# Per-chunk turns, a smaller first weight pack, one product for two query tiles, and a reordered GpSimd sum in a retention and attention kernel

## The chip, the cores and the metric
The kernel runs on the 8 cores of one Trainium2 chip, each of which computes its own share of the batch without talking to the others. The metric is the device time in microseconds of the slowest core. TensorE (PE) multiplies matrices, VectorE (DVE), ScalarE (ACT) and GpSimd (POOL) do elementwise work, and SyncE (SP) issues most of the transfers.

## What is computed
The input is 32 sequences of 256 tokens with 128 features. First come two layers of multi-scale retention (8 heads of width 16), each with a feed-forward part of width 512, then a norm of the sum with the input, then attention with 32 heads of width 4, and per-expert feed-forward parts with a last norm. Cut to what matters here:

```python
for i in range(2):                       # retention layers
    Y = _msr(_layernorm(X, ln1_w[i], ln1_b[i]), Wq[i], Wk[i], Wv[i],
             gn_w[i], gn_b[i], W_G[i], W_O[i], D, sc, sin, cos) + X
    h = _layernorm(Y, ln2_w[i], ln2_b[i])
    h = gelu(h @ ffn_w1[i] + ffn_b1[i])
    X = h @ ffn_w2[i] + ffn_b2[i] + Y
x = _layernorm(x + X)
# then _L0_ffn_ref: norm, q, k, v, softmax(q k / 2) v @ wo + x, gelu expert, norm
```

The residual of the feed-forward part is Y plus the bias ffn_b2. Where the kernel turns a tile, it transposes it on TensorE, so that features stand on the partitions.

## The kernel before
Each core has four sequences, in two units of 512 tokens. A unit is a tile of 128 partitions by 4 chunks by 128 features. The retention layers of both units are interleaved in one list of pieces, written out by hand in `order()` from the constants `BEHIND` and `EARLY`. Every engine walks the same list and issues its own instructions of each piece, in that order, so an instruction that waits holds up all behind it on its engine. Semaphores tie the engines together.

A norm in a layer is made of these steps. VectorE takes the statistics (lines 170 and 175). GpSimd adds eps and raises to the power of -0.5 (lines 182 and 184, `inverse_root`). VectorE applies it, one tensor_scalar per chunk (line 190, `normalise`), and counts a semaphore once, after the last chunk. TensorE waits for that count and transposes four chunks into one bank (line 488, `turn`). ScalarE then scales the bank and writes hT (line 794 for the first norm, 827 for the second, 839 ahead of attention). From hT come the products with wqk (line 506), w1 (line 564) or the attention's projections (line 585). The first norm of a layer is APPLY_1 and TURN_1, the second APPLY_2 and TURN_2. ScalarE loads its function tables ahead of use through `call_table` (line 788).

In the piece ROOT_2 GpSimd computes the root of the second norm and then, with no wait between, resb = res + b2 over 128x512 elements (line 957). VectorE needs resb only at the end of w2 (line 1115). In the last layer GpSimd also adds x1 to resb (line 962). Between APPLY_2 of one unit and TURN_2 stand pieces of the other unit, such as the root of y (lines 1090 and 1092), its turn on TensorE (line 551), Z (lines 1098 and 1101) and O (line 493).

Weights come in four packs, issued by SyncE one behind the other after and between the two input tiles: x of unit 0, first, x of unit 1, second, third, fourth. The first pack holds the identity, the norm columns and wqk of both layers (4 x 2 x 128 columns). VectorE's first work on it is a cast of the identity to bf16 (line 1204), which stands in its queue between the first statistics and the first application. The product wv of the second pack gets its mean removed at line 1196 ahead of the first rotation (lines 1048 to 1052).

The attention runs in 37 slots, 32 of which start a tile of scores. Each takes scores once to get row maxima (lines 626 and 1131) and, four slots later, again with the maximum subtracted (lines 644 and 875), and multiplies with v (line 662). For every pair of query tiles there is one of 16 "maxima": `turn_max` writes q of two tiles by a product with the identity, one matmul of 256 columns per tile (line 602), and adds the transposed negative maxima (line 607); ScalarE stores the bank as q_less (line 867). The ends of the program (experts, last norm, stores) are left as they are.

## Time and profile before

| | us |
|---|---|
| median of 3 runs | 279.72 (279.56 to 279.82) |
| profiled execution | 279.27 |
| its span, slowest core (core 5) | 277.5 |
| fastest core (core 4) | 272.5 |
| PE busy | 241.8 (87%) |
| DVE busy | 182.5 (66%) |
| ACT busy | 134.6 (49%) |
| POOL busy | 72.9 (26%) |

Retention runs from the start to about 140 us, the attention's slots to about 255 us, and the experts to the end. A busy share is a mean over stages with different limits, so what a change is worth has to be read at its place: who waits there, and for whom. A bracket such as [2.10 <-DVE xh L190] behind a row says that the engine stood idle for 2.10 us ahead of it, and that VectorE's write of xh at line 190 ended that. The clock row is the share of full speed that TensorE was granted, in tenths.

### The profile page before, as it was taken

What the parts mean: (1) busy time and instruction counts of PE and PEld (TensorE: products, weight loads), DVE (VectorE), ACT (ScalarE), POOL (GpSimd) and SP (SyncE); (2) the same over time, 40 slices, a digit from 0 to 9 for tenths busy, and PEclk for the clock granted to TensorE, in tenths of its full rate; (3) what the DMA queues carried; (4) which work ended last, traced back from release to release, by engine and by line L of the source; (5) the groups of instructions that cost most, each with busy time, mean ns of one, the idle gap of its engine ahead of it and who ended that gap; (6) DMA issues with size and microseconds to landing.
All of it is one profiled execution on the core that took longest, in us unless ns stands there. A gap on an engine that the chain in (4) does not pass through costs nothing.

```text
span 277.5 us, 5350 instructions; the slowest of 8 cores (272.5 to 277.5 us)
## 1 busy us (share of the span) xinstructions
PE 241.8 (87%) x2100; PEld 136.1 (49%) x2100; DVE 182.5 (66%) x399; ACT 134.6 (49%) x246; POOL 72.9 (26%) x124
## 2 busy tenths in 40 slices
PE   0699797878989899599998998999999999999990
PEld 0357566463745677366654343443433444432690
DVE  1678856454197753845255889999899899910235
ACT  2133031513243030443724157997899699776820
POOL 6103923031011940332560311221113111110003
PEclk9999997795999975779999999999999999999998
DMA  6940000000000000000053331000000000000002
GB/s 142 289 177 1 2 2 0 0 2 0 0 1 0 2 2 0 1 1 2 0 143 87 103 96 31 0 4 2 2 0 4 2 2 0 2 2 0 0 2 76
DMA packets 5160, 8.22 MB, mean 30 GB/s; under 512 B 912, under 2 KB 4240, under 8 KB 5008
## 3 DMA queue, kind: packets, MB, share of 16 engines
q1 hardware_dynamic: 4736, 7.56, 9.6%
q10 hardware_dynamic: 400, 0.33, 0.5%
q8 instruction: 17, 0.28, 0.5%
q14 instruction: 7, 0.06, 0.1%
HBM read 4.21 MB, written 0.52 MB: 17 GB/s over the span
## 4 chain that ended last, share of the span: by engine, by line
PE 71%; DVE 16%; ACT 3%; issue 3%; POOL 3%; DMA 2%; POOLq 0%; DVEq 0%; SPq 0%; ACTq 0%
PE bank L662 11%; PE bank L644 11%; PE bank L506 6%; PE bank L484 5%; PE bank L456 4%; PE bank L493 4%; PE bank L564 4%; DVE xh L190 4%; PE bank L571 3%; PE bank L704 3%; PE bank L626 3%; PE bank L488 3%; PE bank L467 3%; DMA pack<-first 2%; PE bank L602 2%
## 5 line engine op out<-in xcount | busy, mean ns | idle before, releaser
L1131 DVE TENSOR_REDUCE mx<-bank 128x2 f32<-128x512 f32 x128 | 81.4, 685 | 7.9 <-PE bank L626 7.0
L875 ACT ACTIVATE prob_a<-bank 128x512 f32<-128x512 f32 x128 | 71.5, 597 | 18.7 <-PE bank L644 15.8
L626 PE MATMUL bank<-k_rows,q_rows 32*128 32x256 bf16 x256 | 42.3, 272 | 0.3 <-issue 0.3
L662 PE MATMUL bank<-prob_a,v_ones 128*32 128x256 f32 x512 | 40.7, 391 | 0.5 <-ACT prob_a L875 0.5
L644 PE MATMUL bank<-q_less,k_rows 32*128 32x256 bf16 x256 | 39.8, 271 | 0.9 <-DVE mx L1131 0.9
L644 PEld LDWEIGHTS bank<-q_less,k_rows 32*128 32x128 bf16 x256 | 12.5, 92 | 36.2 <-ACT prob_a L875 20.2
L987 POOL CAST m_part<-mx 128x16 bf16<-128x16 f32 x16 | 4.0, 253 | 69.4 <-DVE mx L1131 69.4
L818 ACT ACTIVATE rot_a<-bank 128x512 f32<-128x512 f32 x4 | 2.4, 597 | 37.1 <-PE bank L477 37.1
L488 PE MATMUL bank<-pack,xh 128*128 128x128 f32 x40 | 7.7, 325 | 13.9 <-DVE xh L190 13.7
L564 PE MATMUL bank<-hT,pack 128*128 128x512 f32 x32 | 18.7, 739 | 0.9 <-ACT hT L827 0.9
L506 PE MATMUL bank<-hT,pack 128*128 128x512 f32 x32 | 17.4, 684 | 1.6 <-ACT hT L794 1.6
L456 PE MATMUL bank<-q_own,k_rot 32*128 32x256 f32 x128 | 17.0, 422 | 1.7 <-DVE scratch L1084 1.1
L626 PEld LDWEIGHTS bank<-k_rows,q_rows 32*128 32x128 bf16 x256 | 14.7, 92 | 6.4 <-DVE mx L1131 4.0
L182 POOL TENSOR_TENSOR var<-mv,eps 128x4 f32<-128x4 f32 x10 | 2.0, 200 | 59.1 <-DVE mv L175 59.1
L832 ACT ACTIVATE scratch<-bank,pack 128x512 f32<-128x512 f32 x16 | 11.0, 687 | 12.9 <-PE bank L564 12.8
L662 PEld LDWEIGHTS bank<-prob_a,v_ones 128*32 128x32 f32 x512 | 10.2, 108 | 14.2 <-issue 9.3
L571 PE MATMUL bank<-pack,scratch 128*128 128x128 f32 x128 | 16.0, 277 | 0.2
L571 PEld LDWEIGHTS bank<-pack,scratch 128*128 128x128 f32 x128 | 15.2, 192 | 1.6 <-issue 1.0
L190 DVE TENSOR_SCALAR xh<-res,mv,rstd 128x128 f32<-128x128 f32 x24 | 11.4, 534 | 6.0 <-POOL rstd L184 6.0
L493 PEld LDWEIGHTS bank<-pack,hT 128*128 128x128 f32 x80 | 12.2, 226 | 5.5 <-issue 3.7
L484 PE MATMUL bank<-zeros 128*128 128x512 f32 x28 | 14.9, 630 | 0.0
L493 PE MATMUL bank<-pack,hT 128*128 128x128 f32 x80 | 13.3, 320 | 1.1 <-DVE hT L1101 1.1
(130 smaller groups left out, 406.1 us busy)
## 6 DMA issues: line engine op xcount, KB each, us to landing
q_rows<-part_a SPq DMA_DIRECT2D x24, 64.0 KB, 2.0
pack<-third SPq DMA_DIRECT2D x1, 1286.0 KB, 13.8
k_rows<-part_a SPq DMA_DIRECT2D x19, 64.0 KB, 2.0
pack<-second SPq DMA_DIRECT2D x1, 901.0 KB, 10.6
pack<-fourth SPq DMA_DIRECT2D x1, 835.0 KB, 15.3
pack<-first SPq DMA_DIRECT2D x1, 580.0 KB, 5.9
x<-x SPq DMA_DIRECT2D x2, 256.0 KB, 5.3
k_rows<-part_a ACTq DMA_DIRECT2D x5, 64.0 KB, 2.1
```

Source lines behind the costliest of these rows:

```text
L190: last = nc.vector.tensor_scalar(dst[:, c], src[:, c], mv[:, c, 0:1], rstd[:, c:c + 1], ALU.subtract, ALU.mult)
L456: m = nc.tensor.matmul(out, k_rot[u][rows_of(g), t0:t0 + P], q_own[u][rows_of(g), s, :, c * P:(c + 1) * P], start=True, stop=True)
L484: nc.tensor.matmul(unread[:], zeros[:, 0:P], zeros[:], start=True, stop=True)
L493: t = nc.tensor.matmul(chunk(dst, c), chunk(src, c), weights, start=True, stop=True)
L506: m = nc.tensor.matmul(B(u, b)[:], w["wqk"][:, 2 * i + j, l], hT[u][:], start=True, stop=True)
L564: nc.tensor.matmul(B(u, F_BANK[f])[:], w["w1"][:, l, f * P:(f + 1) * P], hT[u][:], start=True, stop=True).then_inc(f1_mm, 1)
L571: t = nc.tensor.matmul(chunk(B(u, 2), c), chunk(hidden[u][:, f], c), w["w2"][:, l, f], start=(f == 0), stop=(f == NF - 1))
L626: m = nc.tensor.matmul(A_BANK[(a * QUADS + j) % 3][:, i * L:(i + 1) * L], q_rows[u][rows_of(j), t, q0:q0 + P], k_rows[u][rows_of(j), t, s ...
L644: m = nc.tensor.matmul(B_BANK[place["exp", T, f] % RING][:, i * L:(i + 1) * L], k_rows[u][rows_of(j), t, k0:k0 + P], q_less[T // MT % 2][r ...
L662: m = nc.tensor.matmul(PV_BANK[rows_of(j), a * L:(a + 1) * L], v_tile(u, 2 * s + k, t, j), prob_a[T % 2][:, j, k], start=(t == 0 and k == ...
L875: nc.scalar.activation(prob_a[T % 2][:, b_head(f)].rearrange("p k q -> p (k q)"), B_BANK[place["exp", T, f] % RING][:], ACT.Exp, scale=AE ...
L1131: nc.vector.tensor_reduce(mx[a // TILES][:, :, a % TILES, j], A_BANK[(a * QUADS + j) % 3][:].rearrange("p (q k) -> p q k", q=2), AX.X, ALU.max
```

## The change
It has five parts. wqk is split by layer; layer 0's half stays in the first pack, and layer 1's moves to the head of the second. The cast of the identity moves from behind the first statistics to the second rotation of unit 0. `normalise` counts its semaphore after every chunk for the turned tiles, and `turn` waits for the chunk it is about to transpose. `turn_max` makes one product of 512 columns instead of two of 256. And GpSimd waits for the whole application of the second norm before it computes res + b2.

```diff
-FIRST = [("ident", (P,)), ("ln", (4, LAYERS)), ("wqk", (4, LAYERS, P))]
-SECOND = [("xpos", (4, L)), ("mask", (P,)), ("own", (2,)), ...
+FIRST = [("ident", (P,)), ("ln", (4, LAYERS)), ("wqk0", (4, P))]
+SECOND = [("wqk1", (4, P)), ("xpos", (4, L)), ("mask", (P,)), ("own", (2,)), ...
...
+        if by_chunk:
+            last.then_inc(done, 1)
+    if not by_chunk:
+        last.then_inc(done, 1)
...
-            def turn(dst, src, done, chunks=NC):
+            def turn(dst, src, done, chunks=NC, made=None, n=0):
                 for c in range(chunks):
+                    if made is not None:
+                        pe.wait_ge(made, (n - 1) * chunks + c + 1)
                     t = nc.tensor.transpose(chunk(dst, c), src(c), ident)
                 t.then_inc(done, 1)
...
-                for k in range(MT):
-                    nc.tensor.matmul(bank_of[:, k * L:(k + 1) * L], ident_bf[:],
-                                     q_rows[u][:, t0 + k, s * L:(s + 1) * L], start=(k == 0), stop=False,
-                                     skip_group_check=True)
+                nc.tensor.matmul(bank_of[:].rearrange("p (k q) -> p k q", k=MT), ident_bf[:],
+                                 q_rows[u][:, t0:t0 + MT, s * L:(s + 1) * L], start=True, stop=False,
+                                 skip_group_check=True)
...
                 if s == ROOT_2:
                     norm_root(u, norm_no(l, 1))
+                    pool.wait_ge(n2_done, n * NC)
                     nc.gpsimd.tensor_tensor(resb[u][:], res[u][:],
...
-                    if tuple(at) == (0, 0, NORM_1):
+                    if tuple(at) == (0, 0, ROTATE[1]):
+
                         dve.wait_ge(loaded[0], 16)
                         nc.vector.tensor_copy(ident_bf[:], ident)
-                    if tuple(at) == (0, 0, ROTATE[1]):
-
                         dve.wait_ge(loaded[2], 16)
```

The four turns of the retention layers' norms per unit and the one ahead of attention wait by chunk; the turn inside the attention (features of a sequence) doesn't.

## Rows read from the trace of the kernel before

**Rows 1.** Cores: span, mean granted TensorE clock.
```profile
core 5: 277.5 us, clock 0.940
```
**Rows 2.** The page: granted clock in 40 slices, and the chain by engine.
```profile
PEclk9999997795999975779999999999999999999998
...
PE 71%; DVE 16%; ACT 3%; issue 3%; POOL 3%; DMA 2%; POOLq 0%; DVEq 0%; SPq 0%; ACTq 0%
```
**Rows 3.** Instructions in order of time, start: start us, us, engine, line, operation.
```profile
5.99 1.01 POOL L184 TENSOR_TENSOR rstd<-var,minus_half 128x4 f32<-128x4 f32 x1
7.14 0.23 DVE L1204 CAST ident_bf<-pack 128x128 bf16<-128x128 f32 x1 [1.58 <-DMA pack<-first]
7.28 1.11 DVE L190 TENSOR_SCALAR xh<-x,mv,rstd 128x128 f32<-128x128 f32 x4
8.54 1.08 PE L488 MATMUL bank<-pack,xh 128*128 128x128 f32 x4 [8.54 <-DVE xh L190]
...
10.55 6.14 PE L506 MATMUL bank<-hT,pack 128*128 128x512 f32 x8 [0.93 <-ACT hT L794]
...
12.74 0.42 DVE L1196 TENSOR_REDUCE v_mean<-pack 128x16 f32<-128x256 f32 x1
```
**Rows 4.** Transfers: issue, count, KB, us to landing.
```profile
pack<-first SPq DMA_DIRECT2D x1, 580.0 KB, 5.9
```
**Rows 5.** Instructions in order of time, unit 1's second norm, layer 1.
```profile
123.98 3.03 DVE L190 TENSOR_SCALAR xh<-res,mv,rstd 128x128 f32<-128x128 f32 x4 [1.41 <-POOL rstd L184]
...
125.14 1.27 POOL L962 TENSOR_TENSOR resb<-resb,x 128x512 f32<-128x512 f32 x1
127.06 0.66 PE L488 MATMUL bank<-pack,xh 128*128 128x128 f32 x4 [0.54 <-DVE xh L190]
...
129.34 3.60 PE L564 MATMUL bank<-hT,pack 128*128 128x512 f32 x8
```
**Rows 6.** Instructions in order of time, unit 0's second norm, layer 0.
```profile
47.61 1.26 POOL L957 TENSOR_TENSOR resb<-res,pack 128x512 f32<-128x512 f32 x1
47.67 2.05 DVE L190 TENSOR_SCALAR xh<-res,mv,rstd 128x128 f32<-128x128 f32 x4 [1.40 <-POOL rstd L184]
...
48.85 1.28 ACT L788 ACT_TABLE_LOAD   x1
...
50.02 0.43 DVE L1092 COPY rot_a<-g_stat 128x512 f32<-128x512 f32 x1
...
50.93 0.78 ACT L827 ACTIVATE hT<-bank,pack 128x512 f32<-128x512 f32 x1 [0.59 <-PE bank L488]
...
51.76 4.32 PE L564 MATMUL bank<-hT,pack 128*128 128x512 f32 x8
```
**Rows 7.** Instructions in order of time, unit 1's second norm, layer 0.
```profile
60.54 2.05 DVE L190 TENSOR_SCALAR xh<-res,mv,rstd 128x128 f32<-128x128 f32 x4 [1.41 <-POOL rstd L184]
...
62.65 0.66 PE L488 MATMUL bank<-pack,xh 128*128 128x128 f32 x4 [2.10 <-DVE xh L190]
...
64.17 6.64 PE L564 MATMUL bank<-hT,pack 128*128 128x512 f32 x8 [0.87 <-ACT hT L827]
```
**Rows 8.** Instructions in order of time, GpSimd's subtraction beside VectorE's addition.
```profile
140.34 1.16 POOL L975 TENSOR_TENSOR part_a<-left_k,part_a 128x512 bf16<-128x512 f32 x1
...
140.79 0.69 DVE L1115 TENSOR_TENSOR res<-bank,resb 128x512 f32<-128x512 f32 x1 [1.46 <-PE bank L571]
```
**Rows 9.** Instructions in order of time, Z and O of unit 1, layer 1.
```profile
116.76 0.74 DVE L1098 SCALAR_TENSOR_TENSOR xh<-bank,pack,rot_b 128x512 f32<-128x512 f32 x1
...
117.53 0.75 DVE L1101 SCALAR_TENSOR_TENSOR hT<-xh,pack,gate 128x512 f32<-128x512 f32 x1
...
118.33 2.08 PE L493 MATMUL bank<-pack,hT 128*128 128x128 f32 x8 [0.33 <-DVE hT L1101]
```
**Rows 10.** TensorE in order of time, one of the 16 maxima.
```profile
181.01 0.39 PE L602 MATMUL bank<-q_rows,ident_bf 128*128 128x256 bf16 x2
181.24 0.39 PE L607 MATMUL bank<-ident_bf,m_part 128*128 128x128 bf16 x4
```

More of the change, by code:

```diff
@@ L133, in order @@
     return pieces
-FIRST = [("ident", (P,)), ("ln", (4, LAYERS)), ("wqk", (4, LAYERS, P))]
-SECOND = [("xpos", (4, L)), ("mask", (P,)), ("own", (2,)), ("block", (P,)), ("mean", (RH,)), ("wv", (LAYERS, D)),
+FIRST = [("ident", (P,)), ("ln", (4, LAYERS)), ("wqk0", (4, P))]
+SECOND = [("wqk1", (4, P)), ("xpos", (4, L)), ("mask", (P,)), ("own", (2,)), ("block", (P,)), ("mean", (RH,)), ("wv", (LAYERS, D)),
           ("wg", (LAYERS, D))]
@@ L184, in inverse_root, with normalise @@
     nc.gpsimd.tensor_tensor(rstd[:, 0:chunks], var[:, 0:chunks], minus_half[:, 0:chunks], ALU.pow).then_inc(done, 1)
-def normalise(nc, dve, src, dst, mv, rstd, rstd_done, n, done, chunks=NC):
+def normalise(nc, dve, src, dst, mv, rstd, rstd_done, n, done, chunks=NC, by_chunk=False):
     dve.wait_ge(rstd_done, n)
@@ L191, in normalise @@
                                        ALU.subtract, ALU.mult)
-    last.then_inc(done, 1)
+        if by_chunk:
+            last.then_inc(done, 1)
+    if not by_chunk:
+        last.then_inc(done, 1)
 def build(nc, out, x, packs):
@@ L499, in retention @@
                 if s == TURN_1:
-                    pe.wait_ge(n1_done, n)
-                    turn(B(u, 0), lambda c: xh[u][:, c], n1_turn)
+                    turn(B(u, 0), lambda c: xh[u][:, c], n1_turn, made=n1_done, n=n)
                 for i in range(2):
@@ L505, in retention @@
                         for j, b in enumerate((K_BANK, Q_BANK)[i]):
-                            m = nc.tensor.matmul(B(u, b)[:], w["wqk"][:, 2 * i + j, l], hT[u][:], start=True, stop=True)
+                            m = nc.tensor.matmul(B(u, b)[:], w[f"wqk{l}"][:, 2 * i + j], hT[u][:], start=True, stop=True)
                         m.then_inc(kq_mm[i], 1)
@@ L558, in retention @@
                 if s == TURN_2:
-                    pe.wait_ge(n2_done, n)
-                    turn(B(u, 1), lambda c: xh[u][:, c], n2_turn)
+                    turn(B(u, 1), lambda c: xh[u][:, c], n2_turn, made=n2_done, n=n)
                 if s == F1:
@@ L577, in prepare @@
                 if what == "turn":
-                    pe.wait_ge(xh_done, u + 1)
-                    turn(TURN_BANK[u], lambda c: xh[u][:, c], x_turn)
+                    turn(TURN_BANK[u], lambda c: xh[u][:, c], x_turn, made=xh_done, n=u + 1)
                 if what == "project":
@@ L1063, in retention @@
                 if s == APPLY_1:
-                    normalise(nc, dve, src, xh[u], mv[u], rstd[u], n_root[u], norm_no(l), n1_done)
+                    normalise(nc, dve, src, xh[u], mv[u], rstd[u], n_root[u], norm_no(l), n1_done, by_chunk=True)
                 for i in range(2):
@@ L1108, in retention @@
                 if s == APPLY_2:
-                    normalise(nc, dve, res[u], xh[u], mv[u], rstd[u], n_root[u], norm_no(l, 1), n2_done)
+                    normalise(nc, dve, res[u], xh[u], mv[u], rstd[u], n_root[u], norm_no(l, 1), n2_done,
+                              by_chunk=True)
                 if s == F2[-1]:
@@ L1121, in prepare @@
                 if what == "norm":
-                    normalise(nc, dve, res[u], xh[u], mv[u], rstd_a[u], an_root, u + 1, xh_done)
+                    normalise(nc, dve, res[u], xh[u], mv[u], rstd_a[u], an_root, u + 1, xh_done, by_chunk=True)
                 if what == "split":
@@ L1280 @@
         "ln": columns(a["ln1_w"], a["ln1_b"], a["ln2_w"], a["ln2_b"]),
-        "wqk": np.stack(with_partner(a["Wk"]) + with_partner(a["Wq"]), axis=1),
+        **{f"wqk{l}": np.stack([t[:, l] for t in with_partner(a["Wk"]) + with_partner(a["Wq"])], axis=1)
+           for l in range(LAYERS)},
         "own": own, "block": block, "mean": mean,
```

## The prediction
> **What bounds the kernel now.** I read the span and clock of every core first, then the chain of work that ended last by engine, then its pieces in order of time, and last the instructions in order of time around each place that the change touches. The reader is to see two things. The slowest core is core 5 with 277.5 us, and its TensorE ran at 0.940 of the full clock on average [rows 1]. And 71% of its chain is TensorE, 16% VectorE, 3% GpSimd [rows 2]. So a microsecond saved on VectorE counts only where TensorE stands still for it, and from there it is carried to the end by TensorE's queue, because behind each such place TensorE works through the other unit's pieces. The clock row in 40 slices of 6.9 us shows where TensorE is granted less: slices 6 and 7, 9, and 14 to 17 [rows 2]. These stretches lie inside or right behind the retention layers, where the change acts. The profiled execution took 279.27 us, its slowest core 277.5 us, so about 1.8 us lie around the span. The median of the three timed runs is 279.72 us, 0.45 us above the profiled one. I make the sum against 279.27 and add 0.45.
>
> **The start (smaller first pack, cast of the identity moved, first turn by chunk).** Today the root of unit 0 ends at 5.99 + 1.01 = 7.00. VectorE then still waits for the cast of the identity, which the landing of the first pack lets go at 7.14, and applies the norm from 7.28 to 8.39. TensorE turns the four chunks from 8.54 to 9.62, and the first product with wqk starts at 10.55 [rows 3]. The first pack lands 5.9 us after its issue with 580 KB [rows 4]. The change takes 256 KB of it away and puts them ahead in the second, so it lands earlier than the root by all that I can see, and the cast is no longer in front of the norm. The application starts at about 7.05 (0.23 us gained). The four transposes take 1.08 us, 0.27 each, about what a chunk takes on VectorE (1.11 / 4 = 0.28), so they run one chunk behind it. They end about 0.27 + 0.1 after the last chunk's 8.16, at 8.55, against 9.62. That is 1.05 us. What is late next is the second pack: the sum over wv, which waits for it, started at 12.74 [rows 3], and since the bytes ahead of its end are the same, it doesn't come earlier. VectorE would be through with wv at 13.6, and the K product, which starts at 9.5 and takes a little over half of the 6.14 us of its eight records, ends near 12.9. So the first rotation can gain somewhat less than TensorE does. Further, TensorE ran most of this stretch at the lower clock level: eight records took 6.14 us, and eight of the same shape take 3.60 at the full one [rows 5]. If the clock rises when it rose before, 1.05 us of earlier work at half speed is worth only 0.5. I take 0.8, between 0.5 and 1.05. The cast itself now stands at the second rotation of unit 0, where VectorE waits for ScalarE's tanh a little later. It is one instruction of 0.23 us [rows 3] and that wait hides it. Without the cover it would cost its 0.23.
>
> **First second norm (unit 0, layer 0).** GpSimd's sum of residual and bias starts at 47.61 and takes 1.26 us. VectorE's application starts at 47.67 and takes 2.05 us for four chunks [rows 6], against 1.11 us for the same four beside no such work [rows 3]. So 0.94 us are lost because both run at once. This pattern is there four times in the trace: 2.05 us three times, and 3.03 us once. The change makes GpSimd wait for n2_done with the sum, so the application takes 1.11. Behind the waiting instruction stands nothing but the same unit's or the other unit's next root. Here the application ends at 48.78 instead of 49.72, and with turns by chunk the last transpose ends near 49.0 instead of just before 50.93. But then ScalarE is late: it loads a table from 48.85 for 1.28 us and calls it, so it can scale the turned tile from 50.35 at the earliest, instead of 50.93 [rows 6]. The product with w1 then starts at about 51.2 instead of 51.76. I count 0.5. The moved sum (48.85 to 50.1) now lies beside VectorE's spreading copy, which ran at 50.02 for 0.43. If it is held as the application was, it ends at 50.5, where it ended before, so nothing is lost.
>
> **Second one (unit 1, layer 0).** This is the clean case. The application starts at 60.54 and takes 2.05, TensorE has been idle 2.10 when it starts to turn at 62.65, it turns for 0.66, and w1 starts at 64.17 [rows 7]. After: the last chunk ends 0.94 earlier, at 61.65, and only one transpose (0.66 / 4 = 0.17) stands behind it instead of four, which gives another 0.4. Sum 1.35. ScalarE is free there. The moved sum lies at 61.7 to 62.9, beside VectorE's addition of a bank and an SBUF tile. The nearest row for that is the same addition at 140.79, which took its usual 0.69 us while GpSimd subtracted from 140.34 to 141.50 [rows 8]. So it costs nothing. The next root on GpSimd's queue, unit 0's, stands behind that addition and eight statistics instructions of VectorE, so it isn't asked for before the sum is done.
>
> **Third (unit 0, layer 1).** VectorE goes from the application straight on to the two products of Z of the other unit: at 116.76 with the bank, at 117.53 with two SBUF tiles, and at 118.33 TensorE's O product begins, which waited for it [rows 9]. The application is 0.94 us shorter, so Z starts 0.87 earlier, at 115.9. The moved sum starts there too, at 115.95, and ends at 117.2. For an instruction with two SBUF tiles beside GpSimd's sum no row stands. The bounds are the unhindered addition of [rows 8], giving 0.87 gained, and the held application of [rows 6], by which the second product would start at 117.2 instead of 116.67, giving 0.33. The application too has all its data in SBUF, as the second product has, and the addition had a bank. So I take 0.33.
> On this the Trainium skill has a rule that speaks against the change. Its page "SBUF — State Buffer", section "SBUF: two separate sides", says that VectorE in a two-port mode or with two SBUF inputs, and a GpSimd instruction that reads SBUF, lock a shared port pair, and that the loser is blocked for the whole instruction. By that rule the stall follows the sum to its new place (0.33 here); by the freest reading of the rows it does not (0.87). The trace agrees as far as it goes: the held application's first chunk waited about as long as GpSimd's sum took.
>
> **Fourth (unit 1, layer 1).** The application takes 3.03 us because two sums of GpSimd run beside it (the second at 125.14, unit 0's addition of x1). TensorE has other work, so it is idle for only 0.54 us before it turns at 127.06 [rows 5]. After, it isn't idle: 0.54. The second sum now ends at 1.27 + 1.27 behind the application's end at 125.1, so 127.7. VectorE's addition of unit 0 waits for it and for w2, whose product ends near 129. That leaves 1.3 us of cover; without it each microsecond past 129 costs one.
> **The other turns by chunk** (first norm of layer 1, and before attention): TensorE reaches them after the norm is done, or ScalarE is busy with tanh or a table load when they end. I count 0.05, between 0 and 0.3. Waits already fulfilled cost TensorE nothing by any row I see.
>
> **One product for two query tiles.** In each of 16 maxima two products of 256 columns start at 181.01 and the transposes behind them at 181.24 [rows 10]. So 0.23 us are spent where 512 columns at the full clock need 512 / 2.4 = 0.21 us. TensorE sets the pace there. By these rows the gain is 16 x 0.02 = 0.3 at most. The far end is 16 x 0.11 = 1.8, if the second product cost nothing in its new form. I take 0.1, since the distance between the starts leaves no room for anything but the columns.
>
> **Sum.** 0.8 + 0.5 + 1.35 + 0.33 + 0.54 + 0.05 + 0.1 = 3.7 us. 279.27 - 3.7 = 275.6 for an execution like the profiled one, and 276.0 for the median.
>
> **Rivals.**
> (a) The clock gives more. The w1 product behind the 2.10 us wait took 6.64 us for its 8 records [rows 7], and the same took 3.60 at the full level [rows 5]: 3.04 us. What TensorE did before it fell was to stand idle for most of 60.6 to 64.2. The change shortens that stretch from 3.6 to 2.3 us and puts the turns into it. If the clock then doesn't fall, up to 3.0 more are gained: 273.0. With half of it, 274.5. Against it: the reported time is that of the slowest of eight cores, and it needs only one where the clock falls all the same.
> (b) Slower. The idle stretches in the first and third place become longer before w1 and O (TensorE turns earlier, but waits for ScalarE's table and for Z until 51.2 and 118.0), and the whole timeline shifts against the clock. If the slowest core gets two more stretches like the one of [rows 7], 2 x 3.04 = 6.1 us are lost and the time is 276.0 + 6.1 = 282.1. With more than 3.7 + 0.6 = 4.3 us lost it is slower than before.
> (c) The change doesn't do what it says. The first pack isn't what the start waits for (the root ends only 0.14 before the cast starts) and the clock's rise eats the rest, the stall merely moves to Z and the copy, and ScalarE's table hides the first place. Then 1.35 of the second place and 0.54 remain: 1.9, or 277.8. In its extreme form a new slow stretch of half a w1 product (1.5) takes most of that too: 279.4.
>
> **How the numbers follow.** My sum, with its terms within their bounds (start 0.5 to 1.05, Z 0.33 to 0.87, other turns 0 to 0.3, product 0 to 0.3), gives 274.6 to 276.5; only the far end of the product's term (1.8) would go below. With the spread of the timed runs I call it 274.6 to 277.0: chance 0.50. Rival (a), 272.6 to 274.6: 0.24. Rival (c), 277.0 to 280.3: 0.18, of which 0.13 is still faster and 0.05 within 0.2% of before. Rival (b): 0.08. About 0.2% (0.56 us) is what a measurement of this kernel can tell from no change. Faster 0.50 + 0.24 + 0.13 = 0.87, same 0.05, slower 0.08. The range from 272.6 to 279.0 leaves out (b), the end of (c), and a tail of (a), some 0.15.
>
> **What would show it.** Right: all applications of the second norm at about 1.1 us; the first transpose near 7.5 and ScalarE's first scaling near 8.7; the w1 product of unit 1, layer 0, about 2.6 us earlier than now (0.8 + 0.5 + 1.35); the second Z product starting only when GpSimd's sum ends. Wrong: the stretch of the maxima getting shorter by more than 0.3 us (the product's term), the first transpose still waiting for a pack, GpSimd's roots starting late behind the new wait, or slices of the clock row changing by more than one or two tenths, which would make the clock the larger term.

## The result, and the profile after
The changed kernel took 292.96 us (292.09 to 293.89, 5 executions) against 279.74 us (279.56 to 281.74) before: slower by a ratio of 1.046 (95% interval 1.039 to 1.052). The forecast was 276.0 us, with a range from 272.6 to 279.0. Executions in which some cores run at a lower granted clock are normally set aside as disturbed; here they have to be told of, because every execution of the changed kernel in this comparison had such cores, and they are the result.

The cores of the profiled execution (columns: span, mean granted clock) answer to [rows 1]:
```profile
core 0: 267.3 us, clock 0.971
core 1: 268.2 us, clock 0.962
core 2: 290.2 us, clock 0.850
core 3: 290.3 us, clock 0.850
core 4: 276.3 us, clock 0.924
core 5: 266.6 us, clock 0.971
core 6: 289.6 us, clock 0.856
core 7: 289.5 us, clock 0.856
```
Two things are in it. Three cores ended after 267 to 268 us, earlier than any did before the change (272.5 to 277.5), and core 4, with 276.3, inside that range. The other four, two pairs of neighbours, took 290. All eight run the same instructions. The page's clock row and chain, of the slowest core, answer to [rows 2]:
```profile
PEclk9999977798886756588888888888888999999997
...
PE 78%; DVE 13%; ACT 3%; POOL 2%; issue 2%; DMA 1%; POOLq 0%; DVEq 0%; ACTq 0%
```
The 8s in slices 9 to 11 and 17 to 30 are new (slices counted from 0). In stretches of the same execution (columns: stretch, length and TensorE busy, its loads, VectorE, ScalarE, GpSimd, then the granted clock), core 3:
```profile
54.00:66.00 12.00, 10.73 (x59) 7.32 (x58) 6.02 (x26) 4.24 (x7) 3.69 (x5) 1.00 0.00 1
66.00:67.00 1.00, 1.00 (x12) 1.00 (x10) 0.00 (x0) 1.00 (x2) 0.00 (x0) 0.99 0.00 0
67.00:91.00 24.00, 23.04 (x107) 14.96 (x107) 15.69 (x34) 5.42 (x12) 5.00 (x4) 0.81 0.00 0
140.00:224.00 84.00, 82.23 (x712) 33.08 (x711) 64.98 (x114) 50.91 (x94) 19.07 (x50) 0.81 0.15 39
224.00:227.00 3.00, 3.00 (x38) 1.31 (x36) 2.21 (x4) 2.00 (x4) 0.86 (x4) 0.88 0.00 0
230.00:260.00 30.00, 29.37 (x351) 11.71 (x350) 23.99 (x40) 24.86 (x48) 5.03 (x20) 1.00 0.01 2
```
and core 5 of the same execution:
```profile
67.00:91.00 24.00, 21.57 (x165) 13.80 (x167) 18.67 (x39) 5.17 (x11) 8.81 (x5) 1.00 0.00 1
```
So TensorE has a third level besides 0.5 and 1.0: 0.81. Core 3 goes to it at about 66 us, as unit 1's w2 product begins, and leaves it between 224 and 227, some 160 us later. The attention's slots run through that time and TensorE sets their pace.

The spans give the price: 290 against 267 us. Not all of the 23 us is the 0.81 itself, since core 3 also falls to half clock between 92 and 112 us, where core 5 does so only from about 105. A cleaner pair stands in a later run of the changed kernel with one wait more (e9, below), where core 3 has 0.81 from 121 to 279 us and core 5, with the same falls to half clock, has none:
```profile
core 3: 290.6 us, clock 0.864
...
core 5: 270.7 us, clock 0.965
```
There the level costs 20 us.

What the change itself did is seen on core 5. The applications and turns, in order of time, answer to [rows 6], [rows 7] and [rows 9]:
```profile
45.01 1.10 PE L493 MATMUL bank<-pack,xh 128*128 128x128 f32 x4 [0.51 <-DVE xh L190]
...
45.80 1.26 POOL L959 TENSOR_TENSOR resb<-res,pack 128x512 f32<-128x512 f32 x1 [1.23 <-DVE xh L190]
46.02 1.33 DVE L1094 COPY rot_a<-g_stat 128x512 f32<-128x512 f32 x1
...
47.40 1.12 PE L555 MATMUL bank<-pack,rot_a 128*128 128x128 f32 x4 [1.30 <-DVE rot_a L1094]
...
58.84 1.12 DVE L190 TENSOR_SCALAR xh<-res,mv,rstd 128x128 f32<-128x128 f32 x4 [1.41 <-POOL rstd L184]
59.24 1.10 PE L493 MATMUL bank<-pack,xh 128*128 128x128 f32 x4 [0.40 <-DVE xh L190]
...
61.20 3.70 PE L567 MATMUL bank<-hT,pack 128*128 128x512 f32 x8 [0.87 <-ACT hT L828]
...
106.52 1.26 POOL L959 TENSOR_TENSOR resb<-res,pack 128x512 f32<-128x512 f32 x1 [1.23 <-DVE xh L190]
...
107.14 1.20 DVE L1103 SCALAR_TENSOR_TENSOR hT<-xh,pack,gate 128x512 f32<-128x512 f32 x1
```
The application takes 1.12 us instead of 2.05. TensorE starts its transposes 0.40 us into it, and unit 1's w1 takes 3.70 us instead of 6.64 on core 5 and 5.2 to 5.4 on the other seven cores before, because the clock no longer falls at its start. The copy at 46.02 took 1.33 instead of 0.43, and the second Z product 1.20 instead of 0.75: both lie beside the moved sum and were held.

Start times on the fastest core of each of the two profiled executions (core 4 before, core 5 after: both at half clock only near 50, 110 and the end, and before also at 65 to 68):

| start of | before | after | gain |
|---|---|---|---|
| first transpose | 8.13 | 6.66 | 1.5 |
| wqk, unit 0, layer 0 | 10.15 | 8.75 | 1.4 |
| w1, unit 0, layer 0 | 50.00 | 48.31 | 1.7 |
| w1, unit 1, layer 0 | 64.00 | 61.20 | 2.8 |
| wqk, unit 0, layer 1 | 73.25 | 68.75 | 4.5 |
| w1, unit 0, layer 1 | 115.25 | 110.25 | 5.0 |
| w1, unit 1, layer 1 | 124.39 | 118.59 | 5.8 |
| first and last maximum | 152.6, 242.6 | 146.7, 236.6 | 5.9, 6.0 |
| end of span | 272.5 | 266.6 | 5.9 |

The slowest core without 0.81 gains much less, and that is the clock again. Core 4 after the change, which ended at 276.3, and core 5, which ended at 266.6, in the same two stretches:
```profile
32.00:46.00 14.00, 13.53 (x108) 10.21 (x112) 6.53 (x12) 2.86 (x5) 2.70 (x2) 0.53 0.00 1
84.00:104.00 20.00, 18.23 (x190) 12.83 (x190) 13.25 (x24) 5.00 (x10) 11.15 (x4) 0.85 0.01 2
```
```profile
32.00:46.00 14.00, 11.38 (x152) 8.71 (x152) 9.26 (x24) 5.28 (x9) 3.65 (x5) 1.00 0.00 1
84.00:104.00 20.00, 16.64 (x228) 12.65 (x228) 14.72 (x31) 4.09 (x8) 10.55 (x4) 1.00 0.01 2
```
So core 4 ran at half clock in places where core 5 did not. In the five traces of the changed kernel, 34 cores are free of 0.81. Of these, 16 fell to half clock between 84 and 104 us, six of them also between 32 and 46, and their spans are 272.1 to 276.4 us. The other 18 took 266.6 to 271.8.

### The profile page after: what moved, and what is told of

Read it like the earlier page. It is cut to its first block, busy times and chain, and to the rows that moved or that the text cites. A ratio compares the mean times of both kernels' runs of the same rounds, so it can differ in the third digit from the quotient of the medians.

```text
span 290.3 us, 5318 instructions; the slowest of 8 cores (266.6 to 290.3 us)
## 1 busy us (share of the span) xinstructions
PE 260.5 (90%) x2084; PEld 143.7 (49%) x2084; DVE 181.1 (62%) x399; ACT 135.3 (47%) x246; POOL 73.0 (25%) x124
## 4 chain that ended last, share of the span: by engine, by line
PE 78%; DVE 13%; ACT 3%; POOL 2%; issue 2%; DMA 1%; POOLq 0%; DVEq 0%; ACTq 0%
PE bank L663 12%; PE bank L645 10%; PE bank L567 6%; PE bank L510 6%; PE bank L487 6%; PE bank L459 5%; PE bank L574 5%; PE bank L498 5%; PE bank L627 3%; PE bank L470 3%; PE bank L705 3%; PE bank L493 2%; PE bank L603 2%; PE bank L587 2%; DVE mx L1134 2%
## 5 line engine op out<-in xcount | busy, mean ns | idle before, releaser
L1134 DVE TENSOR_REDUCE mx<-bank 128x2 f32<-128x512 f32 x128 | 83.3, 687 | 14.9 <-PE bank L627 14.5
L627 PE MATMUL bank<-k_rows,q_rows 32*128 32x256 bf16 x256 | 45.0, 292 | 0.0
L663 PE MATMUL bank<-prob_a,v_ones 128*32 128x256 f32 x512 | 43.9, 419 | 0.5 <-ACT prob_a L876 0.5
L459 PE MATMUL bank<-q_own,k_rot 32*128 32x256 f32 x128 | 18.8, 467 | 1.7 <-DVE scratch L1086 1.1
L510 PE MATMUL bank<-hT,pack 128*128 128x512 f32 x32 | 18.6, 724 | 1.5 <-ACT hT L795 1.5
L627 PEld LDWEIGHTS bank<-k_rows,q_rows 32*128 32x128 bf16 x256 | 16.0, 95 | 7.6 <-DVE mx L1134 4.6
L567 PE MATMUL bank<-hT,pack 128*128 128x512 f32 x32 | 18.7, 740 | 0.9 <-ACT hT L828 0.9
L574 PE MATMUL bank<-pack,scratch 128*128 128x128 f32 x128 | 18.0, 300 | 0.0
L574 PEld LDWEIGHTS bank<-pack,scratch 128*128 128x128 f32 x128 | 17.2, 213 | 1.6 <-issue 1.2
L487 PE MATMUL bank<-zeros 128*128 128x512 f32 x28 | 17.8, 740 | 0.0
L459 PEld LDWEIGHTS bank<-q_own,k_rot 32*128 32x128 f32 x128 | 11.5, 220 | 6.1 <-DVE scratch L1086 1.8
```

What stands on the lines that cost most here:

```text
L459: m = nc.tensor.matmul(out, k_rot[u][rows_of(g), t0:t0 + P], q_own[u][rows_of(g), s, :, c * P:(c + 1) * P], start=True, stop=True)
L487: nc.tensor.matmul(unread[:], zeros[:, 0:P], zeros[:], start=True, stop=True)
L510: m = nc.tensor.matmul(B(u, b)[:], w[f"wqk{l}"][:, 2 * i + j], hT[u][:], start=True, stop=True)
L567: nc.tensor.matmul(B(u, F_BANK[f])[:], w["w1"][:, l, f * P:(f + 1) * P], hT[u][:], start=True, stop=True).then_inc(f1_mm, 1)
L574: t = nc.tensor.matmul(chunk(B(u, 2), c), chunk(hidden[u][:, f], c), w["w2"][:, l, f], start=(f == 0), stop=(f == NF - 1))
L627: m = nc.tensor.matmul(A_BANK[(a * QUADS + j) % 3][:, i * L:(i + 1) * L], q_rows[u][rows_of(j), t, q0:q0 + P], k_rows[u][rows_of(j), t, s ...
```

## The experiments
The question was why pairs of cores go to 0.81, and which part of the change brings it. I count pairs (cores 0 and 1, 2 and 3, 4 and 5, 6 and 7) whose mean clock is below 0.9: the two cores of such a pair always went together. The kernel before ran in the same sessions, one chip each (the expectations say "call"). "Clear" cores are the others, and a clear execution has no such pair.

| session, chip | kernel | executions with 0.81 | pairs | median us | clear cores, median |
|---|---|---|---|---|---|
| first | before | 0 of 5, by their times | 0 of 20 | 279.7 | |
| first | changed | 6 of 6, the five timed and one more | 12 of 24 | 293.0 | 268.8 |
| A, chip 5 | before | 13 of 13 | 37 of 52 | 298.1 | 276.2 |
| A | e1, without GpSimd's wait | 11 of 11 | 33 of 44 | 296.9 | 273.5 |
| A | e2, pack undone | 3 of 4 | 4 of 16 | 292.4 | 270.3 |
| A | e3, turns undone | 3 of 5 | 5 of 20 | 292.0 | 274.3 |
| A | e5, zeros | 0 of 2 | 0 of 8 | 277.4 | 271.9 |
| B, chip 2 | before (and e6) | 8 of 8 | 28 of 32 | 299.8 | 275.7 |
| B | e7, changed | 4 of 5 | 9 of 20 | 293.3 | 270.2 |
| B | e8, w2 zero | 3 of 4 | 6 of 16 | 291.9 | 270.8 |
| B | e9, idle time back | 4 of 4 | 6 of 16 | 294.6 | 274.0 |
| C, chip 10 | before | 5 of 11 | 6 of 44 | 282.2 | 275.5 |
| C | e10, GpSimd's wait alone | 5 of 6 | 5 of 24 | 294.2 | 274.3 |
| C | e11, changed | 5 of 6 | 13 of 24 | 293.4 | 270.2 |
| C | e12, zeros ahead of w2 | 10 of 11 | 11 of 44 | 295.5 | 275.2 |
| C | e13, two products | 1 of 1 | 2 of 4 | 293.7 | 272.4 |
| D, chip 6 | before | 12 of 12 | 42 of 48 | 299.3 | 276.7 |
| D | e14, idle time back | 7 of 8 | 16 of 32 | 298.1 | 274.9 |
| D | e15, without GpSimd's wait | 9 of 9 | 28 of 36 | 297.1 | 274.2 |
| D | e16, changed | 4 of 7 | 7 of 28 | 290.6 | 271.9 |
| D | e17, zeros | 0 of 5 | 0 of 20 | 277.6 | 272.0 |
| E, chip 10 | before | 17 of 17 | 64 of 68 | 299.3 | 277.6 |
| E | e18, idle time back | 12 of 12 | 32 of 48 | 298.0 | 275.1 |
| E | e19, changed | 5 of 6 | 9 of 24 | 294.8 | 272.0 |

By these medians the changed kernel is slower in the first comparison and in session C (1.04 of the time before), and faster in B, D and E (0.97 to 0.98). Twelve of the executions took 301 to 315 us, with a pair at a mean clock of only 0.77 to 0.83: ten of the kernel before (B, D and E), one of e3 and one of e19. No trace of such an execution was kept, so what the lower clock consists of is not known.

**Undoing parts (session A).** Without GpSimd's wait:
```diff
-                    pool.wait_ge(n2_done, n * NC)
```


> The changed kernel without GpSimd's wait for n2_done, all other parts kept. Theory A (density): in the changed kernel all cores run w1, w2 and wqk from 61 to 72 us at the full clock, since TensorE's idle time ahead of unit 1's w1 in layer 0 is gone, and that is what is answered with a granted clock of 0.81 from 66 us on. Then here the application takes 2.05 us again, TensorE stands idle for about 2 us ahead of that w1, the clock falls to 0.50 there as before the change, no slice shows 0.81, and the slowest core takes 273 to 277 us. Theory B (start): the smaller first pack brings the cores closer together in time, and their load adds up. Then 0.81 is still there and the time stays at 291 to 293 us.


The application took 2.05 us again. 0.81 was there all the same, but for the kernel before on this chip too, in all 13 executions. Both theories had taken it for something that only the changed kernel has, so neither can be read off this run. On clear cores it gives 273.5 us, 1.5 to 3.3 us more than the changed kernel's 270 to 272 in the later sessions. The first pack with wqk of both layers, and the cast back in front of the first application:
```diff
-FIRST = [("ident", (P,)), ("ln", (4, LAYERS)), ("wqk0", (4, P))]
+FIRST = [("ident", (P,)), ("ln", (4, LAYERS)), ("wqk0", (4, P)), ("wqk1", (4, P))]
-SECOND = [("wqk1", (4, P)), ("xpos", (4, L)), ...
+SECOND = [("xpos", (4, L)), ...
...
-                    if tuple(at) == (0, 0, ROTATE[1]):
-
+                    if tuple(at) == (0, 0, NORM_1):
                         dve.wait_ge(loaded[0], 16)
                         nc.vector.tensor_copy(ident_bf[:], ident)
+                    if tuple(at) == (0, 0, ROTATE[1]):
                         dve.wait_ge(loaded[2], 16)
```


> The changed kernel with wqk of both layers in the first pack and the identity's cast back behind the first statistics, all else kept. Theory A (density of w1, w2, wqk in layer 0): the idle time ahead of unit 1's w1 stays short, so 0.81 is there from about 67 us and the time is 291 to 295 us. Theory B (cores closer together by the smaller pack): the first transposes spread over the cores by more than 1 us again, no 0.81, 273 to 277 us.


One execution in four was clear of 0.81, at 275.2 us, and the clear cores' median is 270.3, so the smaller pack is worth nothing that these medians show; what it does at the start is read from the traces further down. Theory A wanted 0.81 at 67 us here; the profiled execution had none. Turns that wait for all four chunks:
```diff
-                    if made is not None:
-                        pe.wait_ge(made, (n - 1) * chunks + c + 1)
+                    if made is not None and c == 0:
+                        pe.wait_ge(made, n * chunks)
```


> The changed kernel with every turn waiting for all four chunks. Theory A: the idle time ahead of unit 1's w1 is longer by about 0.4 us than in the changed kernel and shorter by 0.9 than before the change. If it needs both parts to close it, the clock falls to 0.50 there, no 0.81 follows, and the time is 270 to 276 us; if GpSimd's part is enough, 0.81 stays and the time is 291 to 295 us. Theory B: 0.81 stays, since the start is as in the changed kernel.


Unit 1's idle time ahead of the turn was 1.17 us instead of 0.40, and only one core in eight then had half clock at 64 to 67 us. Three of five executions had 0.81, and the others took 278.8 and 278.9 us. Clear cores: 274.3.

**The same instructions on zeros (sessions A and D).**
```diff
+    a = {k: np.zeros_like(v) for k, v in a.items()}
+    f = {k: np.zeros_like(v) for k, v in f.items()}
```


> The changed kernel with all drawn inputs and weights zero (identity, masks and rotation tables kept), so the same instructions run on zeros, and the output is not the reference's. Theory C (the 0.81 is an answer to the load that the data make in the arrays): no slice shows 0.81 on any core, and the spans of all eight cores are 266 to 272 us. Theory D (it comes from the schedule of instructions alone, whatever the data): 0.81 on four or more cores and 290 us. The Trainium skill, page TensorE: Matmul & The Clock Gate, section Seeing it yourself, has 13/16 of the clock for a whole die once three of its cores run dense matmuls, and says that all-zero operands don't bring it; by that rule the first is seen.

> The changed kernel on zeros (the output is not the reference's), repeated. Theory C (data-made load in the arrays): no pair at 0.81 in any execution, 274 to 278 us, whatever the kernel before shows on this chip. Theory D (the instructions alone): as often as the changed kernel in the same rounds.


No pair in 7 executions on two chips, on which the kernel before had 79 of 100, the changed kernel (D only) 7 of 28. Over all sessions the changed kernel had 0.81 in 24 of 30 executions on real data. The cores of e17's profiled execution:
```profile
core 0: 267.3 us, clock 0.971
core 1: 273.4 us, clock 0.943
...
core 4: 275.7 us, clock 0.925
```
The instructions, their order and their idle times are the same. So 0.81 needs real data in the arrays: the instructions and their idle times alone don't bring it. That is the one cause that the runs show. It also gives the changed kernel's time without 0.81, 276.8 to 278.1 us in seven executions. The falls to half clock are still there: the mean clock of core 4 is 0.925, that of core 0 0.971.

**Where it starts (session B).** The kernel before, on a chip where it has 0.81:


> The kernel before, once more, for its clock by stretch on this chip. If 0.81 is a matter of the changed kernel alone, no slice shows it and the span is 272 to 278 us. If it depends on the chip or the moment as well, as the earlier comparison on another chip suggests (279.6 to 281.7 us on one, 296 to 301 us on the other), it can appear here too, for about 160 us on a pair of cores, and the question becomes in which stretch it starts: in w2 of unit 0, layer 0 (57 us), or in the one behind unit 1's w1 (72 us).


Its core 1, by stretch:
```profile
56.00:60.00 4.00, 4.00 (x35) 3.77 (x34) 1.94 (x9) 0.95 (x2) 0.40 (x2) 0.98 0.02 4
60.00:64.00 4.00, 1.85 (x13) 1.37 (x11) 3.11 (x8) 0.25 (x1) 2.06 (x2) 0.81 0.00 0
...
216.00:220.00 4.00, 4.00 (x50) 1.52 (x52) 3.35 (x6) 3.42 (x7) 0.00 (x0) 0.81 0.02 4
220.00:224.00 4.00, 4.00 (x54) 1.71 (x54) 3.91 (x7) 3.55 (x8) 1.01 (x4) 0.95 0.00 0
```
It goes to 0.81 near 60 us, at the end of unit 0's w2, and back near 220. All four pairs started between 56 and 60 us. So 0.81 is no matter of the changed kernel alone. The changed kernel beside it:


> The changed kernel once more, beside the kernel before on the same chip. If the change itself raises how often a pair of cores goes to 0.81, it shows it in more pairs than the kernel before in the same rounds, with the undisturbed cores at 267 to 276 us against 273 to 281. If the chip decides alone, both show it about equally often and the changed kernel is some 4 us faster either way.


It had it on fewer pairs, 9 of 20 against 28 of 32, and was faster. With the weights w2 of both retention layers zero:
```diff
-        "w1": ..., "w2": a["ffn_w2"].reshape(LAYERS, NF, P, D)...
+        "w1": ..., "w2": np.zeros_like(a["ffn_w2"]).reshape(LAYERS, NF, P, D)...
```


> The changed kernel with zeros for the weights w2 of both retention layers, the same instructions (the output is not the reference's). Theory A2: the products with w2, back to back at the full clock on full arrays, are what lets a pair of cores fall to 0.81 (it started at 57 or 66 us, inside them, in all traces so far). Then no pair shows 0.81, and the time is 272 to 278 us. Theory A3: any dense work does it, such as wqk, w1 or the attention. Then 0.81 starts elsewhere and the time stays where that of the changed kernel is on this chip.


It was not gone (6 of 16). In the profiled execution it started at 17 us, in the wqk and wv products (core 6, below), and on another pair near 118 us. None started in a w2. So w2 is a common place for it and not the only one:
```profile
12.00:16.00 4.00, 4.00 (x18) 2.24 (x18) 3.62 (x8) 0.61 (x1) 0.00 (x0) 1.00 0.94 314
18.00:40.00 22.00, 20.74 (x189) 14.54 (x191) 15.20 (x26) 5.83 (x12) 11.15 (x4) 0.81 0.01 2
174.00:178.00 4.00, 4.00 (x25) 1.25 (x23) 2.79 (x6) 2.35 (x6) 0.36 (x2) 0.81 0.25 78
180.00:184.00 4.00, 3.29 (x45) 1.27 (x41) 4.00 (x10) 2.86 (x6) 1.09 (x4) 1.00 0.00 0
```
From 17 to 178 us are again 160 us, though what runs in them is other work. It is the same in every trace that has it: 57 to 217, 66 to 225, 120 to 280.

**Idle time put back ahead of unit 1's w1 (sessions B, D and E).**
```diff
                 if s == TURN_2:
+                    if (u, l) == (1, 0):
+                        pe.wait_ge(resb_done, n)
```


> The changed kernel, but TensorE's turn for unit 1's second norm in layer 0 waits for GpSimd's moved sum as well, which puts about 2.4 us of idle time back ahead of that w1. Theory A (density behind that w1 raises the odds of 0.81): the clock falls to 0.50 at 62 to 68 us on most cores, fewer pairs show 0.81 than with the changed kernel in the same call, and if none does, the time is 273 to 278 us. Rival E (the fall to 0.81 is decided before, at w2 of unit 0 at 57 us, or by the chip's state): as many pairs as with the changed kernel, 292 to 297 us.

> The changed kernel with TensorE's turn for unit 1's second norm in layer 0 waiting for GpSimd's moved sum. Theory A (it is the w1 at the full clock at 61 to 65 us that leads to 0.81 at 66 to 68 us on chips that are otherwise clear): the profile shows 0.50 at 63 to 68 us on most cores, no core starts 0.81 at 66 to 68 us, and fewer pairs have it than in the changed kernel beside it. Theory E (the chance is spread over all places with w1, w2 and wqk at the full clock): it starts in another place instead, at 57 or 118 to 121 us, and as many executions have a pair at 0.81.

> The changed kernel with idle time put back ahead of unit 1's w1 in layer 0. On a chip where the kernel before has few pairs at 0.81: by theory A this one has few as well (under half of what the changed kernel has in the same rounds) and a median of 276 to 280 us; by theory E (the chance only moves to another place) it has as many as the changed kernel and 292 to 296 us. On a chip where the kernel before has them throughout, no theory is told apart; so far 22 of 48 pairs had it with this kernel there.


The idle time was there (2.51 us ahead of the turn), and the clock fell as in the kernel before. Core 3 of e9:
```profile
64.00:67.00 3.00, 3.00 (x4) 1.02 (x4) 0.81 (x4) 1.20 (x2) 0.00 (x0) 0.50 0.00 0
67.00:116.00 49.00, 42.16 (x348) 29.35 (x347) 33.16 (x74) 14.25 (x27) 14.84 (x9) 0.93 0.00 1
116.00:120.00 4.00, 3.89 (x21) 2.56 (x20) 1.43 (x8) 2.27 (x4) 2.30 (x3) 1.00 0.02 6
121.00:279.00 158.00, 154.86 (x1314) 67.53 (x1313) 100.29 (x181) 101.06 (x185) 29.23 (x80) 0.81 0.08 21
```
No pair of the three profiled executions started at 66 to 68 us. They started at 57 to 58, at about 75, and at 116 to 122, behind the w1 of layer 1. In session B about as many pairs had it as with the changed kernel, 6 of 16 against 9 of 20, and in D and E more, 16 of 32 against 7 of 28 and 32 of 48 against 9 of 24. So theory A, by which the shortened idle time is what brings 0.81, got no support on these chips: taking it back didn't lower the count. Some of the pairs started at 57 to 58 us, ahead of the place where the edit acts (about 60 us), so the edit can't have brought them. It also costs 3 to 4 us on clear cores.

**GpSimd's wait alone, and the changed kernel again (session C).**
```diff
                     norm_root(u, norm_no(l, 1))
+                    pool.wait_ge(n2_done, n)
```


> The kernel before with GpSimd's wait for the application of the second norm alone. By the steps of the prediction the three clean places give 0.5, 0.94 and 0.33 and the fourth 0.54, about 2 us on undisturbed cores (272 to 279 us against 273 to 281). On the fall of a pair of cores to 0.81: so far kernels that keep GpSimd's sum beside the application (the kernel before and the changed one without GpSimd's part) showed it on 94 of 124 pairs on two chips, and those with the sum moved on 30 of 88. Theory F (GpSimd's part changes the odds): here it is on fewer than half of the pairs while the kernel before has it on most of them in the same rounds. Theory G (the start or the turns change the odds): as often as in the kernel before, 296 to 300 us.

> The changed kernel again, in five rounds, to count the pairs at 0.81 beside the kernel before on the same chip. If the chip of the first comparison was a special case, 0.81 shows on fewer pairs than in the kernel before, and the time is 292 to 294 us where any pair has it and 275 to 278 where none has. If the change really makes 0.81 likelier on a chip whose cores otherwise stay clear of it, then on a chip where the kernel before has few or none the changed one has more.


This is the one session in which the kernel before was mostly clear, 6 of 44 pairs, and the changed kernel had 13 of 24. GpSimd's wait alone had 5 of 24. So the sign of the first comparison is seen a second time. By executions the difference is weaker than by pairs, 5 of 6 against 5 of 11. GpSimd's wait alone was worth 1.2 us on clear cores (274.3 against 275.5), and not the 2 us that I had worked out; but its profiled execution has five cores that fell to half clock between 84 and 104 us, so the median mixes the schedule with the clock. Theory F, that this part decides the count, wasn't put to the test here, since its condition (the kernel before with 0.81 on most pairs) wasn't met.

**A product of zeros ahead of each w2 chunk, and two products in the maxima (session C).**
```diff
+                            if f == 0:
+                                nc.tensor.matmul(chunk(B(u, 2), c), zeros[:, 0:P], zeros[:, 0:P], start=True, stop=True)
                             t = nc.tensor.matmul(chunk(B(u, 2), c), chunk(hidden[u][:, f], c), w["w2"][:, l, f],
```


> The changed kernel with one product of zeros (128x128) ahead of each chunk's four w2 products in both retention layers, which the first real product overwrites. It adds 16 products of about 0.23 us, 3.6 us if TensorE sets the pace throughout, so 272 to 280 us on undisturbed cores. Theory H (the load of w2 back to back at the full clock is near a limit, and one fifth less of it stays below): 0.81 on clearly fewer pairs than the changed kernel in the same rounds, and a lower median. If the load of w2 isn't what counts, as many pairs and 296 us.


11 of 44 pairs against 13 of 24, but 10 of 11 executions had one, and the slowest pair sets the time: 295.5 us. The zeros cost 5.0 us on clear cores. Fewer pairs, no lower median: inconclusive for the load, and no gain.
```diff
-                nc.tensor.matmul(bank_of[:].rearrange("p (k q) -> p k q", k=MT), ident_bf[:],
-                                 q_rows[u][:, t0:t0 + MT, s * L:(s + 1) * L], start=True, stop=False,
+                for k in range(MT):
+                    nc.tensor.matmul(bank_of[:, k * L:(k + 1) * L], ident_bf[:],
+                                     q_rows[u][:, t0 + k, s * L:(s + 1) * L], start=(k == 0), stop=False,
...
```


> The changed kernel with the two products of 256 columns back in the maxima. By my term (0.1 us, at most 0.3) the stretch from the first to the last maximum is the same within 0.3 us on a core at the full clock. If one product of 512 columns saves more, it is longer by up to 1.8 us here.


The line's rows in e13 (core 0) and, with one product, in the changed kernel (core 5); columns: duration in ns least, median, most, then first and last start:
```profile
L604 PE MATMUL bank<-q_rows,ident_bf x32: 272/278/283, 154.8 to 244.8; 128*128 128x256 bf16 x32
```
```profile
L603 PE MATMUL bank<-q_rows,ident_bf x16: 389/390/390, 146.7 to 236.6; 128*128 128x512 bf16 x16
```
The stretch is 90.0 us with two products and 89.9 with one. The product is worth 0.1 us. On four of this execution's cores 0.81 started at 67 to 68 us with two products, so it doesn't need the product of 512 columns.

**Where the kernel before has 0.81 throughout, three times more (sessions D and E).**


> The changed kernel without GpSimd's wait. Theory A: as e14, since the idle time ahead of unit 1's w1 is back: fewer pairs than the changed kernel on a chip where the kernel before is mostly clear. If the start or the turns raise the odds, it has as many pairs as the changed kernel there. On a chip where the kernel before has it throughout, this one has too (it had it on 33 of 44 pairs there).

> The changed kernel beside e14, e15 and the kernel before on one chip, to count against. From the other chips: 0.81 on a pair in most executions (14 of 17 so far, a time of 292 to 294 us), and 274 to 278 us in the others.

> The changed kernel beside e18. Clear chip by the kernel before: more pairs than the kernel before (13 of 24 against 6 of 44 the one time it was seen), starting at 66 to 68 us, median 292 to 294 us. Chip on which the kernel before has them throughout: fewer pairs than the kernel before (16 of 48 against 66 of 76 in two calls), median 276 to 294 us.


Without GpSimd's wait 28 of 36 pairs had it, as on chip 5 (61 of 80 together); the changed kernel had 7 of 28, and its median is 0.971 of the time before (290.6 against 299.3 us). In session A the two variants that keep the wait, e2 and e3, had 9 of 36, and the one without it 33 of 44. So on these two chips the wait goes with fewer pairs, as theory F had it, though e14, which keeps it too, had 16 of 32. Session E fell on chip 10 again, where the kernel before now had 64 of 68 pairs, after 6 of 44 in session C. So how near a chip is to 0.81 changes with the moment and is no property of the chip alone. The changed kernel had 9 of 24 there.

## Why the prediction was wrong
**The step that failed** is in the rivals and in how the range was made: the clock was taken to have two levels. Rival (b), the slower one, was priced as two more stretches at half clock (6.1 us), and the range ended at 279.0. The runs showed a third level, 0.81, which a pair of cores keeps for some 160 us. It costs about 20 us, and with the falls to half clock beside it the spans are 22 to 23 us longer. A single pair is enough, since the slowest core is the metric. No term of the sum is near that.
The Trainium skill tells of this level on its page "TensorE: Matmul & The Clock Gate", section "Seeing it yourself": 13/16 of the clock for a whole die once three of its cores run dense matmuls, and none of it with all-zero operands. The prediction has no rival by that rule, and the clock row of the kernel before has no 8. The level and the zeros agree with these traces. That a whole die goes does not: pairs went singly, as in e1, where cores 4 and 5 had 0.81 and cores 6 and 7 did not.

**A second step missed** is how a gain on one core gets to the slowest one. The sum was carried over in full (3.7 us), and further slow stretches were kept for rival (b) alone, at 0.08. The runs showed such stretches on 16 of the 34 clear cores of the changed kernel. Before the change two of eight cores had them, cores 0 and 5, and these were its slowest. In each of the three clear executions with a trace (e11, e16, e19) two or more cores had them, and one of those ended last.

**The sum was right in direction, and most terms in size**, which the clear cores show. Point by point:
- Start: 0.8 forecast, 1.4 measured at wqk (10.15 to 8.75), and 1.5 between the medians of all eight cores (10.54 to 9.06). The transposes did run one chunk behind the norm: from the application's start to wqk it is 3.27 us before, 3.28 with whole turns (e3) and 2.58 with turns by chunk, so the turns gave 0.7 (0.8 forecast). The pack and the cast gave more than their 0.23, which was read off core 5 alone. Five of the eight cores waited for them before the change, core 6, whose root ended at 6.47, longest:
```profile
7.51 0.23 DVE L1204 CAST ident_bf<-pack 128x128 bf16<-128x128 f32 x1 [2.48 <-DMA pack<-first]
7.66 1.11 DVE L190 TENSOR_SCALAR xh<-x,mv,rstd 128x128 f32<-128x128 f32 x4
```
  From the root's end to the application it is 0.04 to 1.19 us there (median 0.5), 0.04 on all cores after the change, and up to 1.4 again with the large pack (e2): some 0.45 gained. The rest, 0.4, is a root that ended earlier, which differs by as much between executions of the changed kernel alone.
- First second norm: 0.5 forecast, 0.3 measured (1.7 less 1.4). That the copy would be held was right, that it loses nothing was not: TensorE waited 1.30 us for it while ScalarE was done.
- Unit 1, layer 0: w1 2.65 us earlier forecast, 2.8 measured.
- Rival (a), the clock no longer falling at that place, came true on 34 of the 38 cores of the changed kernel that reached it clear, where that w1 took 3.70 us; on the four others it took 5.40. It gave 1.7 us (from 2.8 to 4.5 by the wqk of layer 1) and not 3.0: the 6.64 us that priced it stood on core 5 alone, and the other seven cores took 5.2 to 5.4. No clear execution reached the 273.0 of this rival.
- Third: 0.33 forecast, 0.5 measured; the second Z product was held for 0.45 us. By the Trainium skill, page "SBUF — State Buffer", section "SBUF: two separate sides", a VectorE instruction in a two-port mode or with two SBUF inputs and a GpSimd instruction that reads SBUF lock the same pair of ports. The trace agrees: the product took 1.20 us instead of 0.75, the copy 1.33 instead of 0.43.
- Fourth: 0.54 forecast, 0.8 measured.
- Other turns: no idle time ahead of them vanished that is worth more than 0.1 to 0.2 us.
- Product: 0.1 forecast, 0.1 measured.

The clear executions of the changed kernel took 274.3 to 278.2 us (6 of 30, median 277.2), those of the kernel before 279.6 to 281.7 in the first comparison and 279.0 to 282.2 in session C (11 together, median 279.8). So without 0.81 the change is worth 2.6 us on the slowest core, against 5.9 on the fastest and 3.7 forecast. That 276.0 lies among the clear executions is in part luck: the fastest core gained more than the sum, and the slowest less. And it isn't what the kernel takes in most executions.

**What stays open.** Why the changed kernel had 0.81 in the first comparison in all executions, and the kernel before in none, while in sessions B, D and E it had 0.81 on fewer pairs than the kernel before. The changed kernel is at 38 of 96 pairs in sessions B to E, in a narrow band (25% to 54%), while the kernel before goes from 14% to 94% with the session. In the changed kernel and its variants 0.81 started at 66 to 68 us in the first comparison, in e12 and in e13, where unit 1's w1 now runs at the full clock; before the change that w1 ran at half. That this place is what makes the difference on a clear chip was argued and not shown: e14 and e18, which were to test it, fell on chips that weren't clear. Nor is it known whether both kernels of the first comparison met the same moment.

## What to carry to other kernels
A kernel that keeps TensorE busy on all eight cores can lose more to the granted clock than a schedule gives back (20 us and more here, against 6 on the fastest core and 2.6 on the slowest clear one): look in the clock rows for levels other than 0.5 and 1.0, on every core, and count over executions and chips before believing a gain or a loss of some per cent. Price a moved GpSimd operation also at its new place: 0.9 us of stall left the norm, and 0.9 and 0.45 came back at the copy and at Z. Read a term of a sum off all eight cores and not off one: the wait for the pack was 0.3 us on the core that was read and up to 1.2 on others. And judge a schedule by cores with the same falls of the clock, or by the same instructions on zeros, and the kernel by its slowest core.

## What the runs showed of the hardware that I had not expected
- A third level of TensorE's granted clock, 0.81, on pairs of neighbouring cores, singly or together, about 160 us at a time whatever runs in it (17 to 178, 57 to 217, 66 to 225, 120 to 280).
- It was absent in 7 executions on zeros (28 pairs), and there for 79 of 100 pairs of the kernel before in the same sessions.
- It depends on the moment: the same kernel on the same chip had it on 6 of 44 pairs in one session and on 64 of 68 in a later one.
- In the time of 0.81 TensorE still falls to 0.50, and comes back to 0.81 and not to 1.0 (core 3 of the first profile: 0.81 from 96 to 100 us, 0.50 from 102 to 112, 0.81 from 140).
- The changed kernel fell to half clock between 84 and 104 us on 16 of 34 clear cores and not on the 18 others, with the same instructions; the medians of their spans are 274.5 and 268.9 us.
